# Gate and up weights laid out with the model dimension on partitions, scaled by a row made on chip

## The diff under test

The host hands over the gate/up weights so that a block of 128 rows lies in SBUF with the inner index of the model dimension on the 128 partitions, and each partition holds (row i, chunk k) for 128 rows and 16 chunks. The block needs no transposes then, but a row's maximum now crosses partitions: VectorE takes the maximum over the 16 chunks (`wmx`, 128x128), TensorE transposes that, VectorE reduces it and makes the scale and its inverse; ScalarE spreads the inverse over 128 columns, TensorE transposes that, ScalarE copies it to `wrow`; VectorE multiplies the block by the row in place; ScalarE adds 1536 and writes f16 in the order the matmul wants; VectorE takes 1536 off into `wT`. Loads of blocks 0 and 1 move from tiles 12 and 13 to 8 and 10. The running maximum of h (`hmax`) is issued one step later, ahead of the product of the next step.

```diff
-    w1_d = dt("w1", [I2, C], F32, kind="ExternalInput").ap()
+    w1_d = dt("w1b", [2 * NI, 128, C], F32, kind="ExternalInput").ap()
...
-        def absmax(r):
+        def absmax(r, w=()):
...
+            wmx_t[r] = V("reduce_max", wmx(r)[:],
+                         wraw[rbuf(r)][:].rearrange("p (i k) -> p i k",
+                                                    i=128),
+                         axis=AX.X, apply_absolute_value=True,
+                         w=[wld[r]] + list(w) +
+                         ([wmt_t[r - 2]] if r >= 2 else
+                          [wmt_t[0]] if r else []))
+
+        def w_scale(r):
...
+            wmt_t[r] = M("transpose", ps, wmx(r)[:], idf32[:],
+                         w=[wmx_t[r], n_id] +
+                         ([trb["ev"][b]] if trb["ev"][b] else m_free[b]),
+                         last=True)
             q = qsc[:, r % 4:r % 4 + 1]
-            t = V("reduce_max", q, wraw[rbuf(r)][:], axis=AX.X,
-                  apply_absolute_value=True, w=[wld[r]])
+            t = V("reduce_max", q, ps, axis=AX.X, w=[wmt_t[r]])
...
+        def w_spread(r):
...
+            wsp_t[r] = A(wsp(r)[:], onesf32[:], AF.Identity,
+                         scale=qsc[:, 4 + i:5 + i],
...
+        def w_row(r):
...
+            wsr_t[r] = M("transpose", ps, wsp(r)[:], idf32[:],
+                         w=[wsp_t[r], n_id] +
+                         ([trb["ev"][b]] if trb["ev"][b] else m_free[b]),
+                         last=True)
+            wr_t[r] = A(wrow(r)[:], ps, AF.Identity,
...
         def quant(r, w=()):
...
+            wml_t[r] = V("tensor_tensor", x, x,
+                         bass.AP(rw.tensor, rw.offset,
+                                 [[rw.ap[0][0], 128], [1, 128], [0, NC]]),
+                         ALU.mult, w=[wr_t[r], wmx_t[r]])
...
-            quant_t[r] = A(wq16[b][:], wraw[rbuf(r)][:], AF.Identity,
-                           bias=c1536[:], scale=qsc[:, 4 + r % 4:5 + r % 4],
-                           w=[rc_t[r], t_c, wld[r]] + wl)
+            quant_t[r] = A(wq16[b][:].rearrange("p (k i) -> p k i", i=128),
+                           wraw[rbuf(r)][:].rearrange("p (i k) -> p k i",
+                                                      i=128),
+                           AF.Identity, bias=c1536[:], w=[wml_t[r], t_c] + wl)
...
-        def w_transposes(p, k, w=()):
...
-            b, ps, tok = transposes(
-                [wq16[qbuf(r)][:, (hf * 8 + j) * 128:(hf * 8 + j + 1) * 128]
-                 for j in range(8)], [quant_t[r], n_id])
...
+        def w_out(r, w=()):
...
+            t = V("tensor_scalar", wT[p % 2][r % 2][:], wq16[qbuf(r)][:],
+                  1536.0, None, ALU.subtract,
...
+                if ob == 0 and tt in (10, 13):
+                    w_scale(0 if tt == 10 else 1)
+                    w_spread(0 if tt == 10 else 1)
...
+                    if tt == 10:
+                        w_row(0)
+                    if tt == 11:
+                        w_out(0)
+                    if tt == 13:
+                        w_row(1)
                     if tt == 15:
-                        w_transposes(0, 2)
-                        w_transposes(0, 3)
+                        w_out(1, tr_prev)
...
             elif e < 0:
+                if k == 0:
+                    w_scale(2 * (p + 1) + 1)
+                    w_spread(2 * (p + 1) + 1)
+                    quant(2 * (p + 1))
+                if k == 1:
+                    w_row(2 * (p + 1) + 1)
+                    absmax(2 * (p + 2))
+                    w_out(2 * (p + 1))
                 if k == 2:
-                    quant(2 * (p + 2))
-                if k == 0:
+                    w_scale(2 * (p + 2))
+                    w_spread(2 * (p + 2))
                     quant(2 * (p + 1) + 1)
...
+                if k == 3:
+                    w_row(2 * (p + 2))
+                    w_out(2 * (p + 1) + 1)
...
+                        absmax(2 * (p + 2) + 1)
...
+            if s >= 2 and e <= 1:
+                h_max(s - 2)
             if s >= 2:
                 finish_h(s - 1)
```

More of the change, by code:

```diff
@@ L315, in _build @@
                for i in range(4)]
+        wmxs = [at(f"wmx{i}", 62464 + i * 512, 128, F32) for i in range(2)]
+        wsps = [at(f"wsp{i}", 63488 + i * 512, 128, F32) for i in range(2)]
+        wrows = [at(f"wrow{i}", 64512 + i * 512, 128, F32) for i in range(2)]
+        wmx_0 = at("wmx_0", R3 + 16384, 128, F32)
+        wrow_0 = at("wrow_0", R3 + 16896, 128, F32)
+        wsp_0 = at("wsp_0", R3 + 17408, 128, F32)
+        wmx = lambda r: wmx_0 if r < 2 else wmxs[r % 2]
+        wsp = lambda r: wsp_0 if r < 2 else wsps[r % 2]
+        wrow = lambda r: wrow_0 if r < 2 else wrows[r % 2]
         w2raw = at("w2raw", 24576, I, F32)
@@ L910, in load_w @@
             b = rbuf(r)
-            row = (r % 2) * I + (r // 2) * 128
             wl = list(w) + ([quant_t[raw_user[b]]] if b in raw_user else [])
-            wld[r] = D(lwr4[b], wraw[b][:], w1_d[row:row + 128, :], w=wl)
+            wld[r] = D(lwr4[b], wraw[b][:], w1_d[r], w=wl)
             raw_user[b] = r
-        def absmax(r):
+        wmx_t, wmt_t, wsp_t, wsr_t, wr_t, wml_t = {}, {}, {}, {}, {}, {}
+        def absmax(r, w=()):
             if r >= 2 * NI:
                 return
+            wmx_t[r] = V("reduce_max", wmx(r)[:],
[6 more added lines that the diff above has]
+        def w_scale(r):
+            if r >= 2 * NI:
+                return
+            b = trb["n"] % 2
+            trb["n"] += 1
+            ps = half(pM, b)[:, 0:128]
+            wmt_t[r] = M("transpose", ps, wmx(r)[:], idf32[:],
+                         w=[wmx_t[r], n_id] +
+                         ([trb["ev"][b]] if trb["ev"][b] else m_free[b]),
+                         last=True)
             q = qsc[:, r % 4:r % 4 + 1]
-            t = V("reduce_max", q, wraw[rbuf(r)][:], axis=AX.X,
-                  apply_absolute_value=True, w=[wld[r]])
+            t = V("reduce_max", q, ps, axis=AX.X, w=[wmt_t[r]])
+            trb["ev"][b] = t
             t = V("tensor_scalar", s1a[:, r:r + 1], q, 1.0 / 127.0, 1e-8,
@@ L924, in absmax @@
             sc_t[r] = t
-            rc_t[r] = V("reciprocal", qsc[:, 4 + r % 4:5 + r % 4],
-                        s1a[:, r:r + 1],
-                        w=[t] + ([quant_t[r - 4]] if r >= 4 else []))
+            i = r % 4
+            col = qsc[:, 4 + i:5 + i]
+            rc_t[r] = V("reciprocal", col, s1a[:, r:r + 1],
+                        w=[t] + ([wsp_t[r - 4]] if r >= 4 else []))
+        def w_spread(r):
+            if r >= 2 * NI:
+                return
+            i = r % 4
+            wsp_t[r] = A(wsp(r)[:], onesf32[:], AF.Identity,
+                         scale=qsc[:, 4 + i:5 + i],
+                         w=[rc_t[r], t_o] +
+                         ([wsr_t[r - 2]] if r >= 2 else
+                          [wsr_t[0]] if r else []))
+        def w_row(r):
+            if r >= 2 * NI:
+                return
+            b = trb["n"] % 2
+            trb["n"] += 1
+            ps = half(pM, b)[:, 0:128]
+            wsr_t[r] = M("transpose", ps, wsp(r)[:], idf32[:],
[3 more added lines that the diff above has]
+            wr_t[r] = A(wrow(r)[:], ps, AF.Identity,
+                        w=[wsr_t[r]] + ([wml_t[r - 2]] if r >= 2 else
+                                        [wml_t[0]] if r else []))
+            trb["ev"][b] = wr_t[r]
         def quant(r, w=()):
@@ L932, in quant @@
             b = qbuf(r)
+            x = wraw[rbuf(r)][:].rearrange("p (i k) -> p i k", i=128)
+            rw = wrow(r)[:]
+            wml_t[r] = V("tensor_tensor", x, x,
+                         bass.AP(rw.tensor, rw.offset,
+                                 [[rw.ap[0][0], 128], [1, 128], [0, NC]]),
+                         ALU.mult, w=[wr_t[r], wmx_t[r]])
             wl = list(w) + ([wtr_t[q_user[b]]] if b in q_user else [])
-            quant_t[r] = A(wq16[b][:], wraw[rbuf(r)][:], AF.Identity,
-                           bias=c1536[:], scale=qsc[:, 4 + r % 4:5 + r % 4],
-                           w=[rc_t[r], t_c, wld[r]] + wl)
+            quant_t[r] = A(wq16[b][:].rearrange("p (k i) -> p k i", i=128),
+                           wraw[rbuf(r)][:].rearrange("p (i k) -> p k i",
+                                                      i=128),
+                           AF.Identity, bias=c1536[:], w=[wml_t[r], t_c] + wl)
             q_user[b] = r
@@ L939, in quant @@
                 load_w(r + 4)
-        def w_transposes(p, k, w=()):
-            if not 0 <= p < NI:
+        def w_out(r, w=()):
+            if r >= 2 * NI:
                 return
-            r, hf = 2 * p + k // 2, k % 2
-            b, ps, tok = transposes(
-                [wq16[qbuf(r)][:, (hf * 8 + j) * 128:(hf * 8 + j + 1) * 128]
-                 for j in range(8)], [quant_t[r], n_id])
[L948 to L954, removed]
+            p = r // 2
+            t = V("tensor_scalar", wT[p % 2][r % 2][:], wq16[qbuf(r)][:],
```

(90 more changed lines are left out.)

## What the kernel has to compute

```python
x = layernorm(x + attn(x))
x = layernorm(x + ffn(x))

def quant_dequant(v, axis):
    scale = max(max(abs(v), axis, keepdims=True) / 127, 1e-8)
    return clip(round(v / scale), -127, 127) * scale

def ffn(x):                          # x 4096 x 2048 per item, I = 5632
    xq  = quant_dequant(x, -1)
    w1q = quant_dequant(w_gate_up, -1)        # (2 I) x 2048
    gate, up = split(xq @ w1q.T, 2)
    h  = silu(gate) * up
    return quant_dequant(h, -1) @ quant_dequant(w_down, -1).T
```

## The kernel as it stood

| | before |
|---|---|
| median of 3 runs | 3773.34 us (3768.5 to 4087.61) |
| profiled execution, time / span | 3776.22 / 3774.6 us |
| TensorE busy | 3645.3 us (97%) |
| VectorE busy | 2379.6 us (63%) |
| ScalarE busy | 1741.6 us (46%) |
| chain that ended last | TensorE 77%, VectorE 7%, issue 6%, DMA 6%, ScalarE 3% |
| DMA moved | 511.40 MB |

### One profiled run, no edit

The page is one execution under the profiler, slowest core; times in us unless marked ns, Lnnn a source line. Parts: engine busy times, 40 slices in busy tenths (PEclk is TensorE's granted clock), DMA queues, the critical chain, the costliest instruction groups (busy, mean ns, idle before and its releaser), DMA issues.

```text
span 3774.6 us, 55918 instructions; the slowest of 8 cores (3741.6 to 3774.6 us)
## 1 busy us (share of the span) xinstructions
PE 3645.3 (97%) x18464; PEld 1682.3 (45%) x18464; DVE 2379.6 (63%) x3097; ACT 1741.6 (46%) x1644; POOL 146.5 (4%) x93
## 2 busy tenths in 40 slices
PE   6999999999999999998999999999999998999999
PEld 2444444444444443444455555545555443444444
DVE  2327878777777777776666666666666554436252
ACT  2119989888898988223333334334333321001010
POOL 1210000000000000322000000000000000000000
PEclk9999999999999999999999999999999998999999
DMA  8411323111111114445445445455454338688682
GB/s 269 151 56 26 70 57 68 37 37 34 37 29 37 35 35 154 126 134 170 168 149 180 154 160 187 150 162 176 158 164 150 122 103 272 213 274 262 239 302 113
DMA packets 206659, 511.40 MB, mean 135 GB/s; under 512 B 45360, under 2 KB 144048, under 8 KB 177456
## 3 DMA queue, kind: packets, MB, share of 16 engines
q1 hardware_dynamic: 201392, 482.66, 38.8%
q0 software_dynamic: 4992, 25.17, 3.8%
HBM read 430.06 MB, written 111.28 MB: 143 GB/s over the span
## 4 chain that ended last, share of the span: by engine, by line
PE 77%; DVE 7%; issue 6%; DMA 6%; ACT 3%; DVEq 1%; POOL 0%; SPq 0%; ACTq 0%; POOLq 0%
PE pS L124 44%; PE pV L124 23%; PE pM L124 10%; DMA hraw<-h_d 2%; ACT pring L124 2%; DVE hraw L124 1%; DVE tree L124 1%; DMA slab<-w2T_d 1%; DVE pring L124 1%; DVE xt L124 1%; DVE qpre L124 1%; DMA xt<-x_own 1%; DVE q2c L124 1%; DVEq L122 1%; DMA stg<-wvb 0%
## 5 line engine op out<-in xcount | busy, mean ns | idle before, releaser
L124 ACT ACTIVATE pring<-pS,betaM 128x1024 bf16<-128x1024 f32 x1024 | 1097.7, 1113 | 140.8 <-PE pS L124 115.7
L124 PE MATMUL pS<-xqT,wT 128*128 128x512 bf16 x3776 | 835.4, 379 | 0.1
L124 PE MATMUL pS<-qh,k_fm 128*128 128x512 bf16 x2048 | 610.0, 379 | 18.8 <-DVE q2c L124 4.6
L124 PE MATMUL pV<-pring,v_tm 128*128 128x512 bf16 x2048 | 602.9, 379 | 1.4 <-DVE pvraw L124 0.4
L124 PEld LDWEIGHTS pS<-xqT,wT 128*128 128x128 bf16 x3776 | 365.0, 98 | 420.1 <-issue 2.2
L124 PE MATMUL pS<-slab,hq 128*128 128x512 bf16 x1936 | 433.3, 386 | 21.7 <-DMA slab<-w2T_d 8.6
L124 PE MATMUL pV<-xqT,wT 128*128 128x512 bf16 x1856 | 410.9, 380 | 0.0
L124 DVE TENSOR_TENSOR tree<-pring 128x2048 bf16<-128x2048 bf16 x256 | 310.4, 1213 | 90.7 <-ACT pring L124 85.5
L124 ACT ACTIVATE sgl<-gt,s1a 128x512 f32<-128x512 f32 x176 | 127.0, 722 | 453.0 <-DVE gt L124 453.0
L124 PE MATMUL pM<-xo,wq 128*128 128x512 bf16 x1024 | 329.1, 381 | 3.9 <-DMA wq<-wqb 3.9
L124 PEld LDWEIGHTS pS<-qh,k_fm 128*128 128x128 bf16 x2048 | 183.3, 97 | 311.2 <-issue 143.8
(11 more groups left out here) (114 smaller groups left out, 3042.9 us busy)
## 6 DMA issues: line engine op xcount, KB each, us to landing
wraw<-w SPq DMA_DIRECT2D x88, 1024.0 KB, 6.7
slab<-w2T_d SPq DMA_DIRECT2D x128, 704.0 KB, 9.6
w2raw<-w SPq DMA_DIRECT2D x16, 2816.0 KB, 10.7
h_d<-hst SPq DMA_DIRECT2D x176, 256.0 KB, 5.5
hraw<-h_d SPq DMA_DIRECT2D x32, 1408.0 KB, 9.5
stg<-xb SPq DMA_DIRECT2D x32, 1024.0 KB, 6.2
w2T_d<-w2Ts SPq DMA_DIRECT2D x16, 1408.0 KB, 7.9
wq<-wqb POOLq DMA_DIRECT2D x32, 512.0 KB, 5.4
```

What stands on the lines that cost most here:

```text
L124: ins = getattr(e, meth)(*args, **kw)
```

## Measured

Run time stayed within half a per cent, down by 0.37%.

| | before | after |
|---|---|---|
| median | 3773.09 us (7 runs) | 3759.94 us (7 runs) |
| ratio after / before | | 0.9963, 95% interval 0.9949 to 0.9977 |
| profiled execution, span | 3774.6 us | 3756.6 us |
| TensorE busy | 3645.3 us (97%) | 3579.9 us (95%) |
| VectorE busy | 2379.6 us (63%) | 2533.2 us (67%) |

The kernel became faster by 0.37%, 14 us.

A forecast was written before the change was run, and what follows sets the result against it. The prediction took TensorE's instruction count in the gate/up stage as the bound, as long as VectorE keeps up. It summed 3773 - 36 (saving) + 13 (given back) = 3750 us, range 3728 to 3778.

The forecast's parts named there:

- The saving on TensorE: Gate/up stage: f16 transposes removed, 79 us, against f32 transposes added, 48 us; about 31 us saved, up to 40.
- its price: Gate/up stage: each added f32 transpose on TensorE costs at most 0.27 us, from four that took 1.09 us.
- The two steps' distance hides the longer chain: Gate/up steps: the longer chain is hidden by the two steps' distance; no loss was entered for it.
- VectorE keeps up: Gate/up stage: VectorE goes from 19.6 to about 25 us per pair of rows (about 30 us), 84%, below TensorE.
- The forecast's slow case: Gate/up: maximum and multiply each take twice the figure, VectorE needs 34 us per pair; near 3930 us; over 2% slower: 0.08.
- the reduction over groups of sixteen and the broadcast multiply: VectorE, gate/up rows: the multiply over 2048 f32 elements was sized by the reduction over as many, 2.28 us.
- The waits in the output projection: Output projection: TensorE waits about 6 us, twice, for the first row's maxima behind VectorE's normalization and reduction; 12 us given back.
- a little: Start of the gate/up stage: a small loss, which with the output projection's 12 us makes the 13 us given back.

## Looking back

### Why the prediction came out right in total and wrong in its parts

**Main cause.** The 14 us are a difference of two larger amounts in the 160 steady gate/up steps. TensorE's work fell by 0.34 us a step, worth 54 us. Of this, 32 us were lost again, 29 of them to a pile-up on ScalarE: the quantization of a gate/up block and that of a down block in one step, behind which ScalarE was late in copying out a half of the PSUM tile `pM` that TensorE needed next. With the down weights' quantization and transposes issued one step later wherever they shared a step with a gate/up block's, and nothing else changed, the 160 steps took 1164.7 instead of 1193.8 us and the kernel 3724 to 3744 us. The output projection and the first gate/up steps gave back another 5 us.

**The saving on TensorE: mechanism right, size wrong.** The forecast took 79 us off for the f16 transposes, put 48 us on for f32 transposes at up to 0.27 us each, and entered about 36 us. An f32 transpose costs 0.11 us in this stage, so the saving is 60 us over all 176 steps. The step that failed is its price: the busy time of four f32 transposes at 1658 us in the old trace, 1.09 us, taken without a look at the clock there. The windows of the kernel before show it (columns PE, PEld, DVE, ACT, POOL, granted clock, DMA share, GB/s):

```profile
1658.00:1661.00 3.00, 2.95 (x9) 1.61 (x10) 2.79 (x5) 0.00 (x0) 0.00 (x0) 0.50 1.02 335
1680.00:1690.00 10.00, 10.00 (x48) 4.52 (x47) 7.42 (x11) 3.71 (x3) 4.64 (x1) 1.00 0.48 140
```

The sample stood at the lower level, right behind a wait of 4 us of TensorE; there the four start 0.21 to 0.24 us apart, and the rest of the 0.27 is the tail of the last one. The stage that the price was carried to runs at 1.00. The Trainium skill, page TensorE: Matmul & The Clock Gate, section "Wait — 56ns, not 53.3ns?", gives about twice the distance between matmuls at the lower clock (426.7 against 215.7 ns for 512 columns); the trace agrees, with weight loads 0.43 us apart behind a wait of 2.75 us in the kernel after (2063.49 and 2063.91 us) and 0.216 us otherwise.

**"The two steps' distance hides the longer chain": failed in eight places.** The forecast took the longer chain from maximum to weights to be covered by two steps' time; it counted TensorE and VectorE and gave ScalarE no line. ScalarE's quantization of a gate/up block went from 2.08 to 3.80 us, because it now reads with a step of 16 elements: with the block stored in the other order it took 2.00 us again. Followed in the same step by a down block (5.07 us), it delayed ScalarE's copy of the scale row out of PSUM, so that TensorE's next transposes waited for that half of `pM`, 2.75 us in one case. Behind five of the eight waits (core 0) the next 32 matmuls began at the lower clock. Copying that row out on VectorE instead, with ScalarE as loaded as ever, cut the 160 steps to 1176.1 us and left waits of up to 1.7 us for the down block itself. The Trainium skill, page SBUF — State Buffer, section on the DMA port swizzle, says that each access that crosses to a new 16-byte line pays a penalty; the trace agrees on ScalarE (2.00 against 3.80 us) and on VectorE (2.28 against 3.68 us when its reduction read with a step of 128 elements).

**VectorE keeps up: right, for a reason that was not given.** The forecast put it at 84% of a pair of rows; it is busy for 152 of 200 us, 76%, for the most part because the new subtraction costs 0.685 us per row where two evictions cost 1.36. But busy time was not the measure. In the kernel before, VectorE also stood still for 196.5 us in 1000 us, waiting for ScalarE's absolute value in front of the running maximum; 65% busy and 20% blocked leave 15%. The added work, 23 of 200 us net, would fill 12 of these in the mean and leave 3 or 4; and the blocked time grows with the change, as ScalarE's longer quantization (3.80 us) stands ahead of the absolute value. It fits because the change moves that maximum a step later: with the maximum alone put back VectorE stood still for 275.5 us in 1000 us, TensorE waited 97 us for it, and the kernel took 3887 to 3899 us. How much of that the longer quantization makes was not tried. The forecast's slow case (VectorE becomes the limit) was thus real, but by another way than the one named there; the reduction over groups of sixteen and the broadcast multiply cost 2.28 and 2.29 us, as forecast.

**The waits in the output projection: right in cause, too large in the balance.** Forecast were two of 6 us; 6.52 and 5.86 us came. The stretch still grew by only 2.4 us in the median over the cores (8.1 us on core 0, which these waits are of): two waits of 6.8 us together for the normalized tile that stood there in the old trace are gone, and so are four batches of transposes. The forecast counted only what came, not what went. The first eight gate/up steps, entered as "a little", lost 3.0 us: three old waits of 3 us each are gone there, and new ones for the maxima and the scale row came in their place. Both together gave back 5 us, where 13 were entered.

**In total** the forecast of 23 us off against 14 measured rests on an undersized saving and an overlooked loss that nearly cancel, which is luck: without the pile-up the kernel took 3724 to 3744 us, near the lower end of the stated range or just under it. That the running maximum's move is worth nothing by itself in the kernel before is likely, since TensorE had no idle time there to give back, but it was not tried alone.

### What to carry to other kernels

An engine's room is what its busy time and the time it stands blocked in its own queue leave: look at both before adding work, ask what the change does to the blocked time, and move a blocked instruction behind independent work first. When work moves to an engine that was off the critical path, lay its longest instructions of one step end to end and ask which buffer they hold meanwhile; a second periodic task with another period will meet it in some steps and not in others, so look at step lengths one by one, not at the mean. Price an instruction only from rows whose granted clock is that of the stage it goes to.

### What had not been expected of the hardware

- An f32 transpose of 128x128 costs 0.11 us on TensorE from start to start at granted clock 1.00, twice an f16 one (0.45 / 8 = 0.056 us). At granted clock 0.50 four f32 ones started 0.21 to 0.24 us apart.
- Reading f32 with a step costs ScalarE 3.80 us instead of 2.00 for 128x2048 (step of 16 elements), and VectorE's maximum 3.68 instead of 2.28 us (step of 128). A VectorE operand that repeats one element sixteen times costs nothing extra: the multiply with the row takes 2.29 us so, and 2.29 us when the row is read through sixteen times instead.
- A wait of 2.75 us cost a second time: the following step was 9.15 instead of 7.46 us long, its start at the lower clock. Not every such wait did: behind one of 2.67 us the step kept its usual length.
